# Two engines in place of one for evicting the transposed token tiles

**Trace summary.** One profiled execution on the slowest core, in us unless ns is written; L12 is line 12 of the kernel. 1 busy time (PEld: TensorE's weight loads), 2 busy tenths in 40 slices (PEclk: granted clock), 3 DMA queues, 4 the chain that ended last, 5 costly groups with the idle time before them and its releaser, 6 DMA issues.

```text
span 2255.8 us, 41982 instructions; the slowest of 8 cores (2235.4 to 2255.8 us)
## 1 busy us (share of the span) xinstructions
PE 2157.9 (96%) x13596; PEld 1128.6 (50%) x13596; DVE 1406.8 (62%) x2001; ACT 1321.6 (59%) x1603; POOL 122.2 (5%) x230
## 2 busy tenths in 40 slices
PE   3999889999999998999999999999998999999998
PEld 2554434677777775444444444444443444444443
DVE  6873523788888886777777777777765543322221
ACT  3763311777888775777777777777623355332220
POOL 0000110000000000000000000000001000000000
PEclk9999999999999999999999999999999999999999
DMA  9986897898988856999999999999839977965551
GB/s 276 284 196 132 184 195 183 273 288 291 297 293 292 288 198 225 313 305 301 307 305 299 309 308 298 309 304 301 233 90 257 276 270 255 302 228 200 206 200 55
DMA packets 88142, 571.11 MB, mean 253 GB/s; under 512 B 10050, under 2 KB 10050, under 8 KB 25474
## 3 DMA queue, kind: packets, MB, share of 16 engines
q1 hardware_dynamic: 56482, 384.13, 51.9%
q0 software_dynamic: 31456, 184.30, 29.2%
HBM read 547.42 MB, written 48.23 MB: 264 GB/s over the span
## 4 chain that ended last, share of the span: by engine, by line
PE 81%; DMA 8%; DVE 5%; issue 2%; ACT 2%; DVEq 0%; SPq 0%; ACTq 0%; POOL 0%; POOLq 0%
PE pp L1218 34%; PE pp L1339 13%; PE pp L1085 6%; PE pp L1057 4%; PE pp L1170 4%; PE pp L1120 4%; PE pp L1116 4%; PE pp L1277 3%; PE pp L1145 3%; DMA aos<-aob 2%; DMA hpair<-hs 2%; PE pp L1143 2%; DMA xr<-xk 1%; DVE accTw L656 1%; PE pp L1348 1%
## 5 line engine op out<-in xcount | busy, mean ns | idle before, releaser
L497 ACT ACTIVATE ptile<-pp 128x512 bf16<-128x512 f32 (+3 forms) x576 | 305.8, 561 | 126.4 <-PE pp L1149 71.4
L1218 PE MATMUL pp<-xqfm,tw 128*128 128x512 f16 x1024 | 241.9, 379 | 0.2 <-issue 0.2
L1218 PE MATMUL pp<-tsum,ws 128*128 128x512 f16 x1024 | 241.9, 379 | 0.0
L1218 PE MATMUL pp<-xqfm,ws 128*128 128x512 f16 x1024 | 231.6, 379 | 0.0
L554 ACT ACTIVATE td2i<-dst,thr 128x2048 int16<-128x2048 f32 x48 | 96.1, 2002 | 210.0 <-PE pp L1339 158.9
L1170 PE MATMUL pp<-vg,ptile 128*128 128x129 bf16 x2112 | 214.2, 220 | 0.3 <-ACT ptile L497 0.2
L656 DVE TENSOR_REDUCE accTw<-svr 128x1 f32<-128x1024 f32 x160 | 193.6, 1210 | 0.0
L1170 PEld LDWEIGHTS pp<-vg,ptile 128*128 128x128 bf16 x2112 | 153.4, 98 | 63.6 <-issue 7.2
L916 DVE TENSOR_SCALAR td<-td2i 128x2048 bf16<-128x2048 int16 x48 | 33.3, 693 | 216.4 <-ACT td2i L554 216.3
L1339 PE MATMUL pp<-hqa,td 128*128 128x512 bf16 x748 | 163.4, 379 | 1.7 <-DVE hst L989 1.7
L537 ACT ACTIVATE twi<-gst,thr 128x2048 int16<-128x2048 f32 x62 | 124.1, 2002 | 69.3 <-PE pp L1218 69.3
(11 more groups left out here) (190 smaller groups left out, 3435.0 us busy)
## 6 DMA issues: line engine op xcount, KB each, us to landing
gst<-wgt SPq DMA_DIRECT2D x64, 1024.0 KB, 9.2
ust<-wut SPq DMA_DIRECT2D x64, 1024.0 KB, 10.4
dst<-wdt SPq DMA_DIRECT2D x64, 1024.0 KB, 5.7
sgb<-wdt POOLq DMA_DIRECT2D x58, 1024.0 KB, 8.1
svr<-wgt SPq DMA_DIRECT2D x52, 1024.0 KB, 8.6
ssr<-wut POOLq DMA_DIRECT2D x36, 1024.0 KB, 9.8
xr<-xk SPq DMA_DIRECT2D x32, 1024.0 KB, 7.8
hs<-hst POOLq DMA_DIRECT2D x30, 1024.0 KB, 9.1
```

The source lines that it names most:

```text
L497: e.activation(out=ptile[:, n % 4, q0:512], in_=banks[3 + n % 3][:, q0:512], func=AF.Exp, scale=SCALE, bias=EXPB).then_inc(ex_s, 1)
L1218: mm = e.matmul(out=banks[bank_no], lhsT=weights[:, fc, :], rhs=tokens[:, :, fc, :], start=(start and fc == 0), stop=(fc == 7), skip_group ...
```

**Old kernel.**

| quantity | before |
|---|---|
| time, median of 3 runs | 2315.78 us (2256.21 to 2328.6) |
| profiled execution, time | 2257.33 us |
| profiled execution, span of the slowest core | 2255.8 us |
| TensorE, VectorE, ScalarE busy, whole span | 2157.9, 1406.8, 1321.6 us |
| in the stretch from 120 to 140 us: TensorE, VectorE, ScalarE busy | 19.09, 18.09, 14.63 us of 20 |
| copies of transposed tiles on VectorE | 64 of 128x1024, 41.1 us in all |

**Task.**

```python
xn = _layernorm(x, axis=-1)
x = x + _L0_attn_ref(xn, ...) + _L0_ffn_ref(xn, ...)
# attention, the part that the change touches:
q = x @ w_dq.T @ w_uq.T
kv = x @ w_dkv.T @ w_ukv.T
# feed-forward: y = bitlinear(silu(bitlinear(x, w_gate)) * bitlinear(x, w_up), w_down)
# bitlinear rounds activations to 8 bits and weights to -1, 0, 1 times mean(abs(w))
```

**Patch.** Each tile's second half (blocks 8 to 15) is copied out of PSUM by ScalarE instead of VectorE and counted on a new semaphore `tp_s`; the first half stays on VectorE, and `tp_v` now counts one per tile. TensorE's waits are adapted. On ScalarE the eviction of tile j-2 stands behind the normalisation of tile j and ahead of the eviction of projection piece j-5.

```diff
+    def token_place(j, half):
+        gi, sl = divmod(j, 4)
+        cols = slice(512 * (gi % 2) + 128 * sl, 512 * (gi % 2) + 128 * sl + 128)
+        return xnofm[:, 8 * half:8 * half + 8, cols] if gi < 2 else \
+            xnf[:, gi % 2, 8 * half:8 * half + 8, 128 * sl:128 * sl + 128]
...
+        def token_evac(j):
+            gi, sl = divmod(j, 4)
+            if gi >= 4 and sl == 0:
+                e.wait_ge(dkv_mm, 4 * (gi - 1))
+            e.wait_ge(tp_mm, 2 * j + 2)
+            e.activation(out=token_place(j, 1), in_=tbanks[2 * (j % 2) + 1].rearrange("p (f c) -> p f c", c=128),
+                         func=AF.Identity).then_inc(tp_s, 1)
...
                 e.activation(out=xntb[:, j % 3, :], in_=xrs[j % XR][:], func=AF.Identity, scale=rstd[:, j:j + 1],
                              bias=nbias[:, j:j + 1]).then_inc(xn_s, 1)
+                if j >= 2:
+                    token_evac(j - 2)
                 if j >= 5:
                     dkv_evac(j - 5)
...
+        for j in range(NKC - 2, NKC):
+            token_evac(j)
         for d in range(NKC - 5, NKC):
             dkv_evac(d)
...
-                for half in range(2):
-                    e.wait_ge(tp_mm, 2 * j + half + 1)
...
-                    e.tensor_copy(out=dst_x, in_=tbanks[2 * (j % 2) + half].rearrange("p (f c) -> p f c", c=128)
-                                  ).then_inc(tp_v, 1)
+                e.wait_ge(tp_mm, 2 * j + 1)
+                e.tensor_copy(out=token_place(j, 0), in_=tbanks[2 * (j % 2)].rearrange("p (f c) -> p f c", c=128)
+                              ).then_inc(tp_v, 1)
...
                     if i >= 2:
-                        e.wait_ge(tp_v, 2 * (i - 2) + half + 1)
+                        e.wait_ge((tp_v, tp_s)[half], i - 1)
...
                 if cc == 0:
-                    e.wait_ge(tp_v, 8 * (gi + 1))
+                    e.wait_ge(tp_v, 4 * (gi + 1))
+                    e.wait_ge(tp_s, 4 * (gi + 1))
...
-        e.wait_ge(tp_v, 2 * NKC)
+        e.wait_ge(tp_v, NKC)
+        e.wait_ge(tp_s, NKC)
```

More of the change, by code:

```diff
@@ L196, in build_nc @@
                                           sem("nb_v"), sem("xn_s"))
-    tp_mm, tp_v, dkv_mm, dkv_s = sem("tp_mm"), sem("tp_v"), sem("dkv_mm"), sem("dkv_s")
+    tp_mm, tp_v, tp_s, dkv_mm, dkv_s = sem("tp_mm"), sem("tp_v"), sem("tp_s"), sem("dkv_mm"), sem("dkv_s")
     xo_ld, xqn_s, xqm_v, xq_sc, xqr_s, xq_v = ((sem("xo_ld0"), sem("xo_ld1")), sem("xqn_s"), sem("xqm_v"),
@@ L598, in dve_prog @@
                     e.wait_ge(dkv_mm, 4 * (gi - 1))
-                for half in range(2):
-                    e.wait_ge(tp_mm, 2 * j + half + 1)
-                    cols = slice(512 * (gi % 2) + 128 * sl, 512 * (gi % 2) + 128 * sl + 128)
-                    dst_x = xnofm[:, 8 * half:8 * half + 8, cols] if gi < 2 else \
-                        xnf[:, gi % 2, 8 * half:8 * half + 8, 128 * sl:128 * sl + 128]
-                    e.tensor_copy(out=dst_x, in_=tbanks[2 * (j % 2) + half].rearrange("p (f c) -> p f c", c=128)
-                                  ).then_inc(tp_v, 1)
+                e.wait_ge(tp_mm, 2 * j + 1)
+                e.tensor_copy(out=token_place(j, 0), in_=tbanks[2 * (j % 2)].rearrange("p (f c) -> p f c", c=128)
+                              ).then_inc(tp_v, 1)
         def own_scale(it):
```

**After the run.** Slower: a run takes 1.5% more time than it did.

The changed kernel took 2288.75 us (median of 4 runs, 2288.25 to 2290.1). Its ratio to the kernel before is 1.0149, 95% interval [1.0135, 1.0163]: 1.5% slower, about 34 us of 2257. Executions in which the cores of one die ran at a lower clock and took over 1% longer are left out of every ratio, median and list of times from here on; the larger of the times before, 2315.78 and 2328.6 us, are such executions.

The account below looks back on a forecast made before the run. TensorE was taken to set the token stage's pace, with nothing removed from its chain. Waits of 7 x 3.5 = 24.5 us plus about 2 us gave 2257 + 26 = 2283 us, range 2265 to 2300.

Parts of the forecast that it names:

- the mechanism of the waits: Token stage: ScalarE evicts tile j-2 only behind tile j's normalisation, so TensorE waits some 3.5 us before a group's first projection.
- VectorE's copies are not in the chain, so taking them away gains nothing there: Token stage, about 18 to 187 us: TensorE sets the pace, so taking 32 copies from VectorE gains nothing.
- The eviction takes about 1.1 us and just fits into ScalarE's 1.33 us of idle time: Token stage, each iteration: estimated 1.1 us eviction fits ScalarE's 1.33 us wait for TensorE; ScalarE does not become pace-setter.
- TensorE waits some 3.5 us in each of groups 0 to 6, 24.5 us, and about 2 us more by the absolute-value passes: Token stage, groups' first projections: 7 x 3.5 = 24.5 us of waits; four absolute-value passes with evictions behind add about 2.
- The working: Token stage: matmuls start at 128.62, normalisation ends at 131.00, eviction at about 132.1, so TensorE waits some 3.5 us.
- 2257 + 26 = 2283 us: Whole kernel: nothing is removed from the chain and the token stage's waits are added, 1.2% more.
- The way to the other side, that ScalarE runs ahead or that a later wait absorbs the delay: ScalarE's lead, or the own-token store wait after the stage, hides the delay: 2257 us; within 2% had chance 0.88.

**Why the prediction was right in its mechanism and too small in its sum.**

The forecast was 2283 us, 26 more than the 2257 of the profiled execution, with a range of 2265 to 2300. Measured were 2288.75 us, and by the ratio 1.0149 about 34 us more than the kernel before. Direction and the mechanism of the waits held; the sum lacked a term, the slow projections behind each wait, and the range was wide enough to hold it.

**Main cause.** ScalarE evicts the second half of a group's last tile only behind the normalisation two tiles on, and TensorE's first projection of the group waits for it, seven times in the stage. With just those evictions placed one tile earlier, every fourth one, the loss of the whole kernel is gone within its interval: ratio 1.0000 [0.9967, 1.0034] instead of 1.0149. On the core traced the waits make about 25 us, and the projections behind them, at a mean granted clock of 0.50 to 0.65 in the stretches read, about 11 more.

**VectorE's copies are not in the chain, so taking them away gains nothing there: right.** With all second halves on ScalarE at a place where nobody waits for them, the ratio was 1.0004 [0.9963, 1.0045].

**The eviction takes about 1.1 us and just fits into ScalarE's 1.33 us of idle time: right.** It took 1.005 us, and the idle time ahead of the projection's eviction shrank to 0.42 us.

**TensorE waits some 3.5 us in each of groups 0 to 6, 24.5 us, and about 2 us more by the absolute-value passes: right.** The waits ahead of projections rose by 25.2 us on core 3, those ahead of transposes by 0.6. Five of the seven waits are 3.3 to 3.4 us long; one, 5.3 us, has an absolute-value pass ahead of it; group 0's is 5.4 us, where TensorE waited 2.2 us for VectorE before. The working took its times from the third piece of a group (128.62 us), not the first; in the iteration of the first piece at 137.31 us ScalarE's normalisation stands in the same place, so the sum stays.

**2257 + 26 = 2283 us: here the prediction failed.** The sum took the projections behind a wait at their 3.45 us, and so put the cost of a slower clock at nothing without a reason. In groups 1 to 6 they took 5.2 to 6.3 us; behind a wait of 3.32 us the granted clock was 0.50. The projections' busy time rose by 11.1 us. Filling the wait with matmuls whose result is thrown away, with the same delay, brought the clock back to 1.00, the piece back to 3.61 us and the kernel from a ratio of 1.0149 to 1.0097, 11.7 us. With this term the sum is 2257 + 26 + 11 = 2294 us on the core traced; the whole kernel lost a little less, and the stage's shift on the eight cores, 32.2 to 39.7 us, leaves room for that.

**The way to the other side, that ScalarE runs ahead or that a later wait absorbs the delay: did not come.** At a group's first projection ScalarE was held in its turn (6.06 us until 126.58). The transfer of the own tokens (`xqs`) that the chain waits for behind the stage took 22.01 us after and 19.31 before on the same core, so it absorbed nothing.

**What to carry to other kernels.**

When work moves to an engine that takes its instructions in order, ask first what stands ahead of it there, and only then whether the engine has time: here 1 us fitted into 1.33 us, and the place in the order cost 34 us. If the consumer takes a batch, its start hangs on the last piece of the batch; put that one earlier. A standstill of TensorE is to be priced with what follows it: here waits of 25 us brought 11 us more.

**What was unexpected of the hardware.**

In the changed kernel waits of only 3.3 us on TensorE, between stretches of full work, were followed by a granted clock of 0.50. In the kernel before, TensorE stood 0.91 us ahead of the transposes at 123.38, and the clock was 1.00 on both sides.

The length of one wait does not settle it. In the changed kernel's trace of core 5 the piece at 69.48, behind a wait of 3.38 us, took its ordinary 3.61 us, while the first piece of the next group, at 91.83, behind the same 3.38 us, took 5.11; core 4 shows the same pair at 70.51 and 93.02. In the kernel with only the group's last eviction one tile earlier the fall came once on core 3 behind three short waits (timeline: start us, us, instruction, [idle before]):

```profile
102.34 0.61 PE L1060 MATMUL pp<-identb,xntb 128*128 128x128 bf16 x8 [0.92 <-ACT xntb L473]
103.14 0.61 PE L1060 MATMUL pp<-identb,xntb 128*128 128x128 bf16 x8 [0.19 <-ACT xnf L457]
104.32 5.30 PE L1074 MATMUL pp<-xnf,wdkv 128*128 128x512 bf16 x16 [0.57 <-ACT xnf L457]
```

The stretch behind them, with a granted clock of 0.54 (third number from the end):

```profile
104.30:108.00 3.70, 3.68 (x10) 1.34 (x11) 3.10 (x6) 2.43 (x4) 0.00 (x0) 0.54 0.69 268
```

On core 5 of the same run the same three waits, of 0.91, 0.19 and 0.57 us, were followed by a piece of 3.61 us. What decides between the two stays open.
